# x loaded a second time, transposed, for the first of two attentions, with a new step list

## The diff under test

The host hands x over a second time, transposed and not normalised, and four more loads bring it into four tiles `xTA`. Before, x was normalised on VectorE, transposed on TensorE and copied out by ScalarE; these steps for layernorm A are gone, its mean and variance are still computed. The subtraction of the mean is made on the query weights: `center` takes from each row its mean over the 256 input features. The factor of the standard deviation is a scale per token of the exponential, which runs in two halves of 128 tokens; the factor 1/8 moves to the copy of the keys. C has three high and low buffers for its groups 0 to 2, and the wait for the one before the last `ffn` is gone. The first pack of small inputs also holds `w0`. The step list is ordered anew, loads included. The diff below is cut, the list to its beginning and its end.

```diff
-ORDER = """ld_ctx ld_k0 warm.0 warm.6 warm.4 warm.2 warm.3 keys warm.5 heads_k rstd.A.0 warm.1 warm.7 values keys_out stats.A.0 fuse.0.0
-xT.A.0 aggr.A.0 normed.A.0 fuse.0.1 scores.0 stats.A.1 aggr.A.1 fuse.0.2 ld_pack rstd.A.1 normed.A.1 fold.0.0 fold.0.1 xT.A.1
-values_out rstd.A.2 stats.A.2 heads_v scores_max.0 scores_out.0 ld_q0 scores.1 heads_k_out rstd.A.3 aggr.A.2 softmax_sum.0
-xT_out.A.0 probsT.0 softmax_rec.0 fold.0.2 rstd.B.0 fuse.0.3 softmax_out.0 ld_x.0 xT.A.2 attend.0 normed.A.2 scores.2 softmax.0
...
-hidden.5.0 hidden_out.4.0 sums_out hidden.5.1 hidden.6.0 hidden.6.1 hidden.7.0 process.2.1 process.2.0 hidden.7.1 res_out
-hidden_out.4.1 hidden_out.5.0 ld_slot process.3.0 hidden_out.5.1 hidden_out.6.0 hidden_out.6.1 process.3.1 e2.7 hidden_out.7.0
-hidden_out.7.1 procT_out.0 processedT.0 ld_w.3.2 sums procT_out.1 proc_out.0 proc_out.1 mix.0.0 finish processedT.1 ld_w.3.1
...
+ORDER = """fold.0.0 rstd.A.0 keys_out warm.0 warm.6 ld_k0 fold.0.1 warm.4 warm.2 rstd.A.1 ld_ctx warm.3 warm.5 keys ld_w.0.0 center
+stats.A.0 aggr.A.0 scores_max.0 values_out scores_out.0 heads_k_out warm.1 fold.0.2 fuse.0.0 ld_q0 softmax_sum.0 warm.7
+ld_w.0.1 softmax_rec.0 heads_k stats.A.1 fold.0.3 softmax_out.0 bias.0 heads_v_out aggr.A.1 rstd.B.0 ld_v0 fuse.0.1 softmax.0
+ld_xT.0 rstd.A.2 csplit.0 scores_max.1 values scores.0 fuse.0.2 scores_out.1 fuse.0.3 attend_out.0 stats.B.0 probsT_out.0
+heads_v softmax_sum.1 probsT.0 rstd.B.1 scores.1 ld_pack fold.1.0 attend.0 fuse.1.0 softmax_rec.1 l1_keys softmax.1 aggr.B.0
+softmax_out.1 l1_keys_out scores.2 ld_w.0.2 scores_max.2 l1_values_out rstd.A.3 rstd.C.0 rstd.B.2 scores_out.2 ld_x.0 probsT.1
+wqo_lo rstd.C.1 l1_values attend.1 normed.B.0 fuse.1.1 xT.B.0 fuse.1.2 scores.3 attend_out.1 stats.A.2 probsT_out.1 fold.1.1
+ld_w.0.3 fold.1.3 fuse.1.3 aggr.A.2 probsT.2 fold.1.2 ffn.0 xT.B.1 xT_out.B.0 attend.2 ld_b2 stats.B.1 softmax_sum.2 ld_o0
+stats.A.3 softmax.2 aggr.A.3 fold.2.2 rstd.B.3 softmax_rec.2 probsT_out.2 aggr.B.1 softmax_out.2 scores_max.3 bias.1 fuse.2.0
...
+hidden_out.2.1 process.0.0 process.1.0 process.0.1 process.1.1 hidden_out.3.1 e2.4 hidden.4.0 e2.5 hidden_out.4.0 hidden.4.1
+own ld_w.3.2 hidden.5.0 shift.6 hidden_out.4.1 hidden_out.5.0 hidden.5.1 hidden.6.0 hidden.6.1 hidden_out.5.1 ld_w.3.0 part.4
+hidden_out.6.0 shift.7 hidden.7.0 hidden.7.1 process.2.1 process.2.0 part.5 process.3.0 hidden_out.6.1 ld_w.3.3 process.3.1
+processedT.0 sums_out hidden_out.7.0 hidden_out.7.1 res processedT.1 mix.0.0 ld_w.3.1 e2.6 part.6 sums procT_out.0 mix.1.0
+ld_slot e2.7 procT_out.1 mix.0.1 mix.1.1 part.7 proc_out.0 fill.0 ld_slotT res_out proc_out.1 finish
...
-PACK = {"ctx": KT * P, "pe": KT * KEYS, "ident": P, "mask_k": P, "mask_v": PC, "gx": KT, "gs": KT, "w0": GROUPS * OC}
+PACK = {"ctx": KT * P, "pe": KT * KEYS, "w0": GROUPS * OC, "ident": P, "mask_k": P, "mask_v": PC, "gx": KT, "gs": KT}
+CTX_END = PACK["ctx"] + PACK["pe"] + PACK["w0"]
...
-        c_hi = [place(f"c_hi{i}", KT * D, 125 + 4 * i, F32R) for i in range(2)]
-        c_lo = [place(f"c_lo{i}", KT * D, 127 + 4 * i, F32R) for i in range(2)]
-        c_f = place("c_f", KT * D, 129)
+        c_hi = [place(f"c_hi{i}", KT * D, kb, F32R) for i, kb in enumerate((125, 129, 117))]
+        c_lo = [place(f"c_lo{i}", KT * D, kb + 2, F32R) for i, kb in enumerate((125, 129, 117))]
+        c_f = place("c_f", KT * D, 143)
...
-        xTA = [place(f"xTA{i}", KT * GT, 175 + 2 * i) for i in range(2)]
+        xTA = [place(f"xTA{i}", KT * GT, 199 + 2 * i) for i in range(GROUPS)]
...
+            def load_xT(g):
+                sp.dma_start(xTA[g][:, :], xT[g]).then_inc(in_xT[g], 16)
...
-            pool.wait_ge(in_pack, 16)
+            pool.wait_ge(in_ctx, 16)
...
-                g_.tensor_tensor(sc["rs" + ch], sc["ve" + ch], sc["mhalf"][:, 0:2], ALU.pow).then_inc(rs_ready[ch], 1)
+                rs = sc["rsA"][:, 2 * g:2 * g + 2] if ch == "A" else sc["rs" + ch]
+                g_.tensor_tensor(rs, sc["ve" + ch], sc["mhalf"][:, 0:2], ALU.pow).then_inc(rs_ready[ch], 1)
...
             def xT(ch, g):
                 act.wait_ge(xT_psum, XT_TURN[ch, g] + 1)
-                if ch == "A":
-                    if g >= 2:
-                        act.wait_ge(sc_psum, g - 1)
-                    copy(xTA[g % 2][:, :], xT_bank(ch, g), xTA_done)
-                    return
...
             def keys():
                 act.wait_ge(k0_psum, 1)
-                copy(kT0[:, :], bank[0][:, 0:4 * KEYS], kT0_done)
+                a_.activation(kT0[:, :], bank[0][:, 0:4 * KEYS], ACT.Copy, scale=DH0 ** -0.5).then_inc(kT0_done, 1)
...
             def softmax(g):
                 act.wait_ge(e_in, g + 1)
-                a_.activation(probs[:, :], probs[:, :], ACT.Exp, scale=DH0 ** -0.5).then_inc(e_out, 1)
+                act.wait_ge(rs_ready["A"], g + 1)
+                for u in range(2):
+                    half = probs[:, u * P:(u + 1) * P]
+                    last = a_.activation(half, half, ACT.Exp, scale=sc["rsA"][:, 2 * g + u:2 * g + u + 1])
+                last.then_inc(e_out, 1)
...
                 act.wait_ge(c_biased, g + 1)
-                if g >= 2:
-                    act.wait_ge(b_out, g - 1)
                 if g == GROUPS - 1:
                     copy(c_f[:, :], bank[5], c_hid)
                 else:
-                    copy(c_hi[g % 2][:, :], bank[5], c_hid)
+                    copy(c_hi[g][:, :], bank[5], c_hid)
...
-                if g >= 1:
+                if g >= 1 and ch == "A":
+                    dve.wait_ge(ve_ready[ch], g)
+                elif g >= 1:
...
+            def center():
+
+                dve.wait_ge(in_q0, 16)
+                wq = wq0s[:, :].rearrange("p (i d) -> p i d", d=D)
+                v_.tensor_reduce(sc["qsum"], wq, AXX, ALU.add).then_inc(q_sum, 1)
+                dve.wait_ge(q_sum, 1)
+                v_.scalar_tensor_tensor(out=wq, in0=sc["qsum"].unsqueeze(2).to_broadcast([P, 4, D]), scalar=-1.0 / D, in1=wq,
+                                        op0=ALU.mult, op1=ALU.add).then_inc(q_centred, 1)
...
             def heads_k():
 
-                pe_.wait_ge(in_q0, 16)
+                pe_.wait_ge(q_centred, 1)
...
             def scores(g):
-                pe_.wait_ge(xTA_done, g + 1)
+                pe_.wait_ge(in_xT[g], 16)
                 if g == 0:
                     pe_.wait_ge(a_done, 4)
                 else:
                     pe_.wait_ge(e_in, g)
                 for u in range(2):
                     for k in range(KT):
-                        last = mm(bank[2][:, u * P:(u + 1) * P], xTA[g % 2][:, k * GT + u * P:k * GT + (u + 1) * P],
+                        last = mm(bank[2][:, u * P:(u + 1) * P], xTA[g][:, k * GT + u * P:k * GT + (u + 1) * P],
                                   a_f[:, g * (KT * P) + k * P:g * (KT * P) + (k + 1) * P], start=k == 0, stop=k == KT - 1, skip_group_check=True)
                 last.then_inc(sc_psum, 1)
...
             def probsT(g):
                 pe_.wait_ge(p_ready, g + 1)
-                if g >= 1:
+                if g == 0:
+                    pe_.wait_ge(in_pack, 16)
+                else:
...
+            "xT": c(turned(a["x"][b]).reshape(GROUPS, GT, KT, P).transpose(0, 3, 2, 1).reshape(GROUPS, P, KT * GT)),
```

More of the change, by code:

```diff
@@ L57 @@
[L57 to L83, removed]
@@ L84 @@
-hidden.5.0 hidden_out.4.0 sums_out hidden.5.1 hidden.6.0 hidden.6.1 hidden.7.0 process.2.1 process.2.0 hidden.7.1 res_out
-hidden_out.4.1 hidden_out.5.0 ld_slot process.3.0 hidden_out.5.1 hidden_out.6.0 hidden_out.6.1 process.3.1 e2.7 hidden_out.7.0
-hidden_out.7.1 procT_out.0 processedT.0 ld_w.3.2 sums procT_out.1 proc_out.0 proc_out.1 mix.0.0 finish processedT.1 ld_w.3.1
-ld_slotT mix.1.0 mix.0.1 mix.1.1 fill.0 part.7
+ORDER = """fold.0.0 rstd.A.0 keys_out warm.0 warm.6 ld_k0 fold.0.1 warm.4 warm.2 rstd.A.1 ld_ctx warm.3 warm.5 keys ld_w.0.0 center
@@ new lines @@
+wqo_lo rstd.C.1 l1_values attend.1 normed.B.0 fuse.1.1 xT.B.0 fuse.1.2 scores.3 attend_out.1 stats.A.2 probsT_out.1 fold.1.1
+ld_w.0.3 fold.1.3 fuse.1.3 aggr.A.2 probsT.2 fold.1.2 ffn.0 xT.B.1 xT_out.B.0 attend.2 ld_b2 stats.B.1 softmax_sum.2 ld_o0
+stats.A.3 softmax.2 aggr.A.3 fold.2.2 rstd.B.3 softmax_rec.2 probsT_out.2 aggr.B.1 softmax_out.2 scores_max.3 bias.1 fuse.2.0
+normed.B.1 csplit.1 ffn_out.0 stats.C.0 scores_out.3 attend_out.2 fold.2.0 rstd.C.2 aggr.C.0 fuse.2.1 softmax_sum.3 fold.2.1
@@ new lines @@
+xT_out.B.1 ffn.1 softmax.3 fold.2.3 normed.C.0 softmax_rec.3 wqo fold.3.0 fuse.2.2 probsT.3 stats.B.2 ld_x.1 ffn_out.1 xT.C.0
+aggr.B.2 ld_xT.1 softmax_out.3 fold.3.2 fuse.2.3 attend.3 query.0 fuse.3.0 normed.B.2 fold.3.3 ld_w.1.0 xT.B.2 probsT_out.3
+stats.C.1 xT_out.C.0 aggr.C.1 bias.2 sig.0.0 fold.3.1 xT.C.1 fuse.3.1 fuse.3.2 csplit.2 normed.C.1 attend_out.3 query_out.0
+ffn.2 sig.0.1 query.1 val.0.1 squares.1 val.0.0 squares.0 fuse.3.3 stats.B.3 xT_out.B.2 aggr.B.3 xT_out.C.1 se_scale xT.C.2
@@ new lines @@
```

(54 more changed lines are left out.)

## What the kernel has to compute

```python
def _layernorm(x, eps=1e-05):
    return (x - mean(x)) / sqrt(var(x) + eps)          # over the last axis

def _L0_xattn_ref(x, hint_control, Wq, Wk, Wv, Wo, bo):  # 8 heads of 64, 4 windows
    hc = hint_control + pe[None]
    q, k, v = heads(x @ Wq), heads(hc @ Wk), heads(hc @ Wv)
    # window w: 256 queries against 16 keys
    sim = einsum('bhwid,bhwjd->bhwij', qb, kb) * 64 ** -0.5
    out = einsum('bhwij,bhwjd->bhwid', softmax(sim), vb)
    return merge(out) @ Wo + bo

def _L0_ffn_ref(x, W1, b1, W2, b2):                      # 8 groups of 256 tokens, no activation between
    h1 = einsum('gmh,goh->gmo', xg, W1) + b1
    return einsum('gmo,gho->gmh', h1, W2) + b2

x = x + _L0_xattn_ref(_layernorm(x), ctx, ...)
x = x + _L0_ffn_ref(_layernorm(x), ...)
x = x + _L1_xattn_ref(_layernorm(x), ctx, ctx, ...)      # 16 heads of 16, sigmoid scores
x = x + _L1_ffn_ref(_layernorm(x), ...)                  # soft mixture: logits, softmax over tokens and over slots, GELU
```

## Baseline

| | |
|---|---|
| median of 3 runs | 199.73 us (199.14 to 200.04) |
| span of the profiled execution, slowest core | 197.2 us |
| the other cores of that execution | 195.4 us and more |
| TensorE busy | 191.5 us, 97% |
| weight loads of TensorE | 160.6 us, 81% |
| VectorE busy | 112.5 us, 57% |
| ScalarE busy | 115.0 us, 58% |
| GpSimd busy | 44.3 us, 22% |
| read from HBM | 16.49 MB |

### Profiler output for the unedited kernel

The page is one execution under the profiler, slowest core; times in us unless marked ns, Lnnn a source line. Parts: engine busy times, 40 slices in busy tenths (PEclk is TensorE's granted clock), DMA queues, the critical chain, the costliest instruction groups (busy, mean ns, idle before and its releaser), DMA issues.

```text
span 197.2 us, 3466 instructions; the slowest of 8 cores (195.4 to 197.2 us)
## 1 busy us (share of the span) xinstructions
PE 191.5 (97%) x1340; PEld 160.6 (81%) x1340; DVE 112.5 (57%) x239; ACT 115.0 (58%) x197; POOL 44.3 (22%) x54
## 2 busy tenths in 40 slices
PE   8999999999999999899999999999999999999995
PEld 8999788898898888668888789898988976584562
DVE  0023779768688548648556494798985960000243
ACT  2007418767867553657615969647396957949300
POOL 1011013503141300424310140000000680944000
PEclk9999999999999999999999999999999999999999
DMA  6899999999100000200060000000000000000001
GB/s 136 254 311 336 328 332 343 341 327 332 53 0 0 3 0 0 58 0 0 3 213 0 3 2 0 0 3 0 0 0 3 0 0 0 0 5 0 0 3 53
DMA packets 4914, 16.97 MB, mean 86 GB/s; under 512 B 545, under 2 KB 1057, under 8 KB 4514
## 3 DMA queue, kind: packets, MB, share of 16 engines
q1 hardware_dynamic: 4898, 16.75, 26.3%
HBM read 16.49 MB, written 0.26 MB: 85 GB/s over the span
## 4 chain that ended last, share of the span: by engine, by line
PE 76%; DMA 7%; DVE 6%; SPq 4%; ACT 3%; issue 1%; POOL 1%; DVEq 0%
PE psum L291 13%; PE psum L293 12%; PE psum L292 12%; PE psum L1009 12%; DMA wo0s<-in_wo 7%; PE psum L1141 4%; PE psum L1239 4%; PE psum L891 3%; PE psum L1183 3%; PE psum L1067 3%; PE psum L998 2%; PE psum L1083 2%; PE psum L979 2%; POOL small L418 1%; DVE l_s L804 1%
## 5 line engine op out<-in xcount | busy, mean ns | idle before, releaser
L1009 PE MATMUL psum<-w12r 128*128 128x256 f32 x128 | 30.0, 381 | 0.0
L1009 PEld LDWEIGHTS psum<-w12r 128*128 128x128 f32 x128 | 23.5, 190 | 2.9
L568 ACT ACTIVATE w12r<-w12r,w_neg 128x255 f32<-128x255 f32 x32 | 13.8, 497 | 8.8 <-DMA w12r<-in_fw 8.8
L291 PE MATMUL psum<-e_lo,xn_hi 128*128 128x256 f32 x64 | 18.3, 287 | 0.0
L292 PE MATMUL psum<-e_hi,xn_lo 128*128 128x256 f32 x64 | 18.1, 283 | 0.0
L293 PE MATMUL psum<-e_hi,xn_hi 128*128 128x256 f32 x64 | 18.1, 283 | 0.0
L643 DVE BATCH_NORM_STATS2 small<-xs 128x6 f32<-128x256 f32 x32 | 12.0, 415 | 10.8 <-DMA xs<-in_x 10.5
L843 DVE RECIPROCAL rec<-psum 128x512 f32<-128x512 f32 x1 | 3.4, 3356 | 25.2 <-PE psum L1215 25.2
L452 POOL TENSOR_TENSOR part_sum<-part_sum,l_s 128x1024 f32<-128x1024 f32 x6 | 14.4, 2393 | 10.9 <-ACT l_s L599 10.1
L418 POOL TENSOR_TENSOR small<-small 128x2 f32<-128x2 f32 x16 | 12.2, 764 | 18.9 <-DVE small L658 17.8
L291 PE MATMUL psum<-xTD_lo,se_hi 128*128 128x256 f32 (+1 forms) x44 | 15.3, 348 | 0.0
(11 more groups left out here) (182 smaller groups left out, 466.8 us busy)
## 6 DMA issues: line engine op xcount, KB each, us to landing
w12r<-in_fw SPq DMA_DIRECT2D x16, 512.0 KB, 14.3
xs<-in_x SPq DMA_DIRECT2D x4, 256.0 KB, 11.1
slot_s<-in_slot SPq DMA_DIRECT2D x1, 1024.0 KB, 15.0
se_f<-in_slotT SPq DMA_DIRECT2D x1, 1024.0 KB, 19.5
w_f<-in_w SPq DMA_DIRECT2D x1, 1024.0 KB, 5.7
wo0s<-in_wo SPq DMA_DIRECT2D x1, 640.0 KB, 14.7
wk0s<-in_wk SPq DMA_DIRECT2D x1, 512.0 KB, 5.4
wq0s<-in_wq0T SPq DMA_DIRECT2D x1, 512.0 KB, 8.7
```

The lines of the kernel that those rows point to most:

```text
L291: nc.tensor.matmul(outp, lhs[0], rhs[1], start=start, stop=False, skip_group_check=True)
L568: last = a_.activation(first, first, ACT.Identity, bias=w0_neg[:, at:at + 1])
L1009: last = mm(bank[5][:, m * D:(m + 1) * D], w12r[g % WBUFS][:, w1c + m * P:w1c + (m + 1) * P], w12r[g % WBUFS][:, w2c:w2c + D], start=c == ...
```

## Measured

Faster: a run takes 1.2% less time than it did.

| | before | after |
|---|---|---|
| median of 4 runs each | 199.88 us (199.14 to 200.14) | 197.34 us (196.86 to 198.09) |
| ratio | | 0.988 (95% interval 0.984 to 0.992) |
| span of the slowest core | 197.2 us | 195.0 us |
| TensorE busy | 191.5 us | 188.6 us |
| ScalarE busy | 115.0 us | 112.6 us |

The kernel became faster by 1.2%, 2.5 us. The lines of TensorE from 0 to 60 us in the kernel after; there is none left with `lnA`, the padding is as it was the earlier trace rows.

What follows compares the result with a forecast made beforehand. From 20 us on TensorE was taken as what the time is made of. Sum: 199.7 - 1.8 (transposes) - 0.4 (output-weights wait) + 0.4 (new short waits) = 197.9 us, range 196.2 to 199.9.

Steps and rivals of the forecast that it cites:

- The transposes' slots: On TensorE, the 16 transposes of the first normalised x go; at 0.44 us for four, they are worth 1.8 us.
- The wait for the output weights: TensorE's wait at 24 us, 0.4 us, should go, as more fused products stand before it.
- The new short waits, 0.4 us in all: An allowance of 0.4 us added for new short waits, such as the first attend for its values.
- The first attend: Named example of a new short wait: it waits for its values, which arrive through two additions on VectorE.
- The end of the kernel, "even": At the end GELU and exponentials no longer alternate, but copies queue behind the exponentials: no net change.
- The transfers: Second copy of x, 1 MB, 3.1 us of transfers at 337 GB/s; by cumulative bytes each weight still lands before its product.
- the list changes the order of the work and not its amount: The new list brings the first feed-forward products ahead of the attention, changing the order of TensorE's work, not its amount.
- The strongest way to the other side: Longer transfers and new order put 0.5 us waits into TensorE at six places, 3 us: 200.7 us; slower given 0.12.

## Review

### Why the prediction was right, and where luck helped

The forecast was 197.9 us, faster, and 197.34 us was measured, faster by 2.5 us. The outcome was right. One step of the sum, the transposes, was right in its reason and nearly in its size; two others were wrong, in opposite directions, and that the total came within 0.6 us is luck.

**The main cause.** TensorE is busy nearly throughout, so its slots and its waits are the time. The gain is the 16 transposes of the first attention's x that are gone, and a better order of the last block, less a collision that the new list brought in. Each of the three has a run; the sizes are those of the median of the eight cores' spans, here called the median core, averaged over four executions of each kernel (194.6 us for the kernel after).

- With 16 transposes put back into the new kernel the median core took 196.3 us, 1.7 us more; the time rose by 1.2 us (197.34 to 198.52).
- With the old order of the last block in the new kernel it took 195.9 us, 1.3 us more, and the time was 198.83 us, 1.5 us more; the stretch from that block's first transposes to its last product took 84.99 us instead of 83.78.
- GpSimd's pass for the low part of the query weights (2.36 us) fell onto VectorE's normalising passes (2.77 us instead of 0.73), and TensorE waited. Moved apart, the median core took 193.2 us, 1.5 us less, and the time was 195.79 us, 1.55 us less.

That is 1.7 + 1.3 - 1.5 = 1.5 us of the 1.9 us by which the median core became faster (196.6 us in 26 executions of the kernel before). The slowest core, which makes the time, became faster by 2.8 us (198.0 to 195.25): the cores also lie closer together, and no run isolates that part.

**The transposes' slots.** The prediction took 0.44 us for four from the chain, not the 2.4 us of modelled ends for all, and so 1.8 us for all. 1.7 us was measured. This step held.

**The wait for the output weights.** It was to go, 0.4 us, and it went: TensorE is busy for all 5 us from 20 to 25 us, where it had been busy for 4.61. It was 0.4 us on the slowest core and 0.3 us on one other, none on five of the rest, and counts for the time only as far as it made that core the slowest.

**The new short waits, 0.4 us in all.** This step failed. The first attend, which was named, waited for nothing. The wait came at 54 us, and the collision behind it is worth 1.5 us by itself. The prediction costed the passes that go and come on VectorE, but did not ask which passes of VectorE and GpSimd the new list puts side by side. The trace of the kernel before has a small case of it, a subtraction on VectorE under the end of the same GpSimd pass (36.06 to 38.42 us); it took 1.12 us, and 0.43 us in the kernel after, where GpSimd made that pass at another time:

```profile
L633 DVE TENSOR_TENSOR kc_lo<-kc_f,kc_hi x1: 1117/1117/1117, 37.6 to 37.6; 128x256 fp32r<-128x256 f32 x1
```

The Trainium skill says in "SBUF — State Buffer", section "Who interferes with whom", that VectorE and GpSimd share a pair of ports, that a `tensor_scalar` can take it in a two-port mode, and that whoever issues first holds it for the whole instruction. The trace agrees: GpSimd began at 50.66 us and ended at 53.02, VectorE's pass began at 50.72, and that one pass took 2.45 us where its like take 0.41.

**The end of the kernel, "even".** This step failed too. The new order of the last block made it shorter by 1.2 us. In the traces it differs at two places, the GELUs ahead of the last exponentials and the hidden tiles in fewer, longer stretches. Copies queued behind the exponentials, as was said, but TensorE waited only 0.3 us for them. The prediction looked at one end of a list whose whole last block was new.

**The transfers.** The prediction held that each weight still lands before its product. On six of the eight cores that was so; on the other two TensorE waited 0.4 and 0.9 us for the fold of a weight on ScalarE. As a reason it was thin: TensorE stands behind other engines' steps, which stand behind late data. In the kernel before, the same 1 MB, loaded and not used, made 202.31 us of 200.11. The new code in the old list took 203.44 us against 200.24. So the second copy of x costs 2.2 us where the steps stay as they are, more than the transposes bring. In the new list the change as a whole gains; that its places for the loads, the folds and the attention's statistics are what hides the copy is likely and not shown. The prediction said that the list changes the order of the work and not its amount, and made nothing of it; the order decides whether this change gains 2.5 us or loses 3.2.

**The strongest way to the other side**, new waits at six places for 3 us, did not come for the whole kernel: the waits of TensorE on the slowest core, without the one at its start, summed to 2.0 us before and to 3.1 us after, and the largest is the collision's 1.2 us. (Its own sum was off by 0.2 us: 199.7 - 2.2 + 3 is 200.5, not 200.7.) As a mechanism it was real: with the 1 MB loaded in the old kernel, TensorE waited 2.5 us behind folds of late weights.

What stays open is why the cores came closer together. The slowest lay 1.4 us above the median core in the 26 executions of the kernel before and 0.6 us in the four after, so it is not the draw of one execution. The traces show where, for one execution each. Before, core 1, the slowest, began its first projection 0.68 us behind core 3, the fastest (7.91 and 7.23 us), and the last block's first transposes 1.74 us behind (109.11 and 107.37 us); part of the 1.06 us in between is its wait for the output weights. After, core 4 was 0.74 us behind core 5 at the same first point (9.36 and 8.62 us) and 0.75 us at the second (108.25 and 107.50 us). So the new order kept its slowest core free of late landings there. Which of its steps does that, no run isolates.

### What to carry to other kernels

On a kernel whose main engine is full, cost a change in three parts: the slots that it removes, the transfers that it adds and who stands behind their first user in each engine's order, and, for a list ordered anew, every pair of VectorE and GpSimd passes that it puts side by side. A second copy of an input in another layout is not free because its own use comes late: here 1 MB among the weights cost 2.2 us in the order of before, and only the kernel with its loads and steps ordered anew came out ahead. When a gain comes out as forecast, put the removed work back and take the new order away one at a time: here the transposes and the order of the last block were each worth over 1 us, and a third term that nobody had named took 1.5 us away again.
